# Another order of turns, score banks and projections in the attention groups of a four-layer graph transformer

## The chip, the cores and the metric

The kernel runs on one core of one Trainium2 chip. The metric is the time on the device in microseconds (us) from the first to the last instruction, as the median of several runs.

## The reference, cut to what matters

There are 1250 nodes with 512 features and 21250 edges. Four layers of a graph network run one after the other, then a graph convolution. All weights and data are fp32. One layer is:

```
y = norm(x) * (1 + cond @ s1_w + s1_b) + cond @ b1_w + b1_b
q, k, v = y @ wq + bq, y @ wk + bk, y @ wv + bv      # 4 heads of 128
attn = softmax over the edges of each source node of q[src] . k[dst]
x = x + (segment_sum(attn * v[dst], src)) @ wo + bo
y = the same kind of norm(x) with s2, b2
x = x + relu(y @ m_w1 + m_b1) @ m_w2 + m_b2
```

The kernel does the attention densely: a table `l_table` holds for each pair of nodes the logarithm of the number of edges between them (a very large negative number where there are none). So softmax over edges is a dense softmax of scores plus table row, 1250 by 1250, for each head.

## The kernel before, in words

Nodes are in NT = 10 tiles of 128 rows (the last has 98). To keep fp32 accuracy, each operand is held as a rounded part (`_hi`) and a rest (`_lo`), and each product is three matmuls (`mm3`, recorded at line 1487): hi by hi, hi by lo, lo by hi. The engines each have a program of their own, an order written out by hand, and wait for one another by counting semaphores (`wait(name, n)`); an engine never goes past a wait, so the order in which its steps are written is the order in which they run.

Attention of a layer goes head by head (h = 0 to 3), and within a head by groups g = 0 to 4 of two tiles. In a group this happens, side by side, for different tiles:

- **Scores.** Tile i needs 1250 columns of scores. They lie in PSUM over two and a half banks: even tiles in banks 0, 1 and 226 columns of bank 2, odd tiles in 286 columns of bank 2, in bank 3 and 452 columns of bank 4. `scores(i, chunks)` makes them, three matmuls for each bank. The scores of a group g are those of the two tiles of the next group.
- **mask(i)** on VectorE (line 1240) adds the table row `Lr`, takes the scores out of PSUM into `prob` and finds the row maximum; **exp(i)** on ScalarE (line 829) turns them into exponentials with their sum, and issues the DMA of a later table row; **recip(i)** on VectorE (lines 1246, 1248) makes the factor 1/sum.
- **Turns.** `turn(h, g, r)`, r = 0 to 4 (line 1703), transposes four 128 by 128 blocks of the group's two tiles into one of two PSUM banks (5 and 6 in turn). ScalarE takes them out as `PT_hi` (`pt_hi_`, line 847) and VectorE as `PT_lo` (`pt_lo_`, line 1256). A turn waits until the bank of the turn before last has been emptied by both (`pt_split`). Turns 0 and 2 are also the first to read the group's first and second tile and wait for its exp.
- **Output of a head.** `out_heads` multiplies `PT` by v, 10 tiles of three matmuls, into bank 7; ScalarE and VectorE take it out as `oT_hi` and `oT_lo` (lines 852, 1260).
- **Projection.** `project(h, g, j)` multiplies one of the two tiles of `oT` by `wo`, three matmuls of 512 columns, also into bank 7 (a few last ones go to banks 2 to 4), and `add_wo` on VectorE (line 1271) adds the result, times 1/sum, to `x`.
- **Pieces.** Weights come in pieces by DMA from the SP queue; `piece_hi` on ScalarE (line 878) and `rest` on GpSimd (lines 632, 633) split them. `pieces(h, g, r)` says after which turn a piece is due.

Bank 7 has a wait of its own, handed on from one user to the next:

```
def take_m(name, n):
    wait(*m_last[0])
    m_last[0] = (name, n)
```

`out_heads` calls `take_m("o_split", ...)` at its first tile, and `project` calls `take_m("x_added", ...)`: so each of them first waits for what the one before it in bank 7 left as its condition.

A group with g below 4 runs on TensorE as: `out_heads` of the group before (g above 0), then turn 0, two score banks, projection 0, turn 1, bank 2, turn 2, projection 1, turn 3, two score banks, turn 4, bank 2. The last group of a head (g = 4) interleaves its turns with the five chunks of q and k of the next head (`qk`), and behind it `out_heads` of that group stands in two halves between the scores of the next head's first two tiles. In the last head it is `close()` instead, which interleaves the turns with the norm of the MLP: `cond(n)` makes scale and bias rows (matmuls of `stacks_sb` by `cstack`), `center` and `norm` on VectorE (lines 1179, 1186) apply them, `turn_y` (line 1621) transposes the result, `y_hi_` and `y_lo_` (lines 806, 1191) split it, and `hidden` begins the MLP. `stats` (lines 1209, 1212) makes mean and variance of x.

Of the kernel before, what the change touches and what calls it, by code (L numbers as in the profile page):

```python
# [28 lines left out]
NT = -(-N // P)  # L29
# [4 lines left out]
H = 4  # L34
# [19 lines left out]
GROUPS = NT // 2  # L54
# [54 lines left out]
MLP1 = QKO + 3 * H  # L109
# [27 lines left out]
def build(nc, T, out):  # L137
    ctx = ExitStack()
    with ctx:
# [141 lines left out]
        S = {name: sem(name) for name in PER}  # L281
# [430 lines left out]
        def _(act):  # L712
# [84 lines left out]
            def layer(l, ahead):  # L797
# [102 lines left out]
                for h in range(H):  # L900
                    for g in range(GROUPS):
                        last, more = g == GROUPS - 1, h < H - 1
                        i = NT * h + 2 * g + 2
                        if g:
                            exp(i - 1)
                            if more or not last:
                                o_hi_(h, g - 1)
                        for r in range(5):
                            pt_hi_(h, g, r)
                            if last and not more and r == 2:  # L910
                                o_hi_(h, g - 1)
                            if g == 0 and r == 0 and h:
                                exp(i - 1)
                            if last and more:
                                qk_hi_(h + 1, r)
                            for n in pieces(h, g, r):
                                piece_hi(n)
                        if not last:
                            exp(i)
                    if h < H - 1:  # L920
                        exp(NT * (h + 1))
                        o_hi_(h, GROUPS - 1)
# [57 lines left out]
        def _(dve):  # L980
# [214 lines left out]
            def layer(l, ahead):  # L1195
# [113 lines left out]
                for h in range(H):  # L1309
                    for g in range(GROUPS):  # L1310
# [6 lines left out]
                                o_lo_(h, g - 1)  # L1317
                        elif h:
                            mask(i - 1)
                        for r in range(5):  # L1320
                            pt_lo_(h, g, r)
                            if last and not more:
                                if r == 0:
                                    center(NT)
                                if r == 1:
                                    norm(NT)
                                if r == 2:
                                    o_lo_(h, g - 1)
                            if last and more:
                                qk_lo_(h + 1, r)  # L1330
                            if g == 0 and r == 1:
                                recip(i - 1)
                            if r in (0, 2) and not (last and not more):
                                if g:
                                    add_wo(h, 2 * g - 2 + r // 2)
                                elif h:
                                    add_wo(h - 1, NT - 2 + r // 2)
                            if r == 1 and not last:
                                mask(i)
                        if not last:  # L1340
                            mask(i + 1)
                        if g and not last and not more:
                            stats(NT + 2 * g - 2)
                            stats(NT + 2 * g - 1)
                    if h < H - 1:
                        mask(NT * (h + 1))
                        recip(NT * (h + 1))
                        o_lo_(h, GROUPS - 1)
                add_wo(H - 1, NT - 4)
                center(NT + 1)  # L1350
                norm(NT + 1)
                y_lo_(NT)
                add_wo(H - 1, NT - 3)
                y_lo_(NT + 1)
# [130 lines left out]
        def _(pe):  # L1485
# [140 lines left out]
            def layer(l, ahead):  # L1626
# [48 lines left out]
                def scores(i, chunks):  # L1675
# [7 lines left out]
                                k_lo[:, lo - off:hi - off], True, True)  # L1683
                    return m

                def scores_a(h, t, part):
                    i = NT * h + t
                    if part == 0:
                        scores(i, (0, 1) if t % 2 == 0 else (3, 4))
                    else:  # L1690
                        scores(i, (2,)).then_inc(S["scores_ready"], 1)

                def turn(h, g, r):
                    n = (GROUPS * h + g) * 5 + r
# [11 lines left out]

                ORDER = (8, 9, 0, 1, 2, 3, 4, 5, 6, 7)
                FIRST, SECOND = ORDER[:5], ORDER[5:]

                def out_heads(h, g, tiles, order=ORDER):  # L1710
                    if order[0] in tiles:
# [103 lines left out]
                for h in range(H):  # L1815
                    for g in range(GROUPS):
# [8 lines left out]
                        for r in range(5):  # L1825
# [135 lines left out]
```

## Time and profile before

| what | value |
|---|---|
| time before, median of 3 runs | 1825.14 us (1821.85 to 1825.99) |
| profiled execution, span from first to last instruction | 1824.4 us |
| its own time beyond the span | not recorded apart; the median of the runs is 0.7 us above the span |
| TensorE busy | 1739.3 us (95%) |
| VectorE busy | 1211.2 us (66%) |
| ScalarE busy | 856.7 us (47%) |
| GpSimd busy | 397.9 us (22%) |
| granted TensorE clock, mean | 0.990 of full |

The page groups instructions by line of the kernel, engine and operation. `ps<-k_hi,q_hi` is a matmul that writes PSUM from these two tiles; `[0.30 <-DVE PT_lo L1256]` behind a row of the timeline means that the engine was idle for 0.30 us before it and that PT_lo of VectorE (DVE), line 1256, released it. The timeline gives for each instruction its start and its duration, both in us. Matmuls are pipelined and the end of one is modelled, so it lasts, as it is shown, beyond the start of the next; the distance from start to start is the pace. PE is TensorE, ACT ScalarE, POOL GpSimd.

### The profile page before, as it was taken

The page shows a single profiled execution, that of the slowest core. Times are in us where ns is not written, and L with a number is a line of the kernel's source. Part 1 is how long each engine was busy: PE and PEld are TensorE (multiplying, and loading weights), DVE is VectorE, ACT ScalarE, POOL GpSimd, SP SyncE. Part 2 cuts the span into 40 slices and gives each one's busy share as a digit, 9 for nine tenths or more (in the row PEclk, how much of TensorE's full clock was granted, in tenths as well). Part 3 has the DMA queues.
Part 4 walks back from the last instruction along what each step waited for, and adds up shares of the span by engine and source line. Part 5 has one row for each costly group of instructions (what it writes and reads, how often), then busy time and mean ns, then how long its engine had stood idle before and what let it go on. Part 6 is the DMA issues. An engine that isn't in the chain of part 4 may idle for free.

```text
span 1824.4 us, 28469 instructions
## 1 busy us (share of the span) xinstructions
PE 1739.3 (95%) x10800; PEld 1468.9 (81%) x10800; DVE 1211.2 (66%) x2234; ACT 856.7 (47%) x1539; POOL 397.9 (22%) x500
## 2 busy tenths in 40 slices
PE   4897999999999999999999999999999999999898
PEld 3565788888788888888878888888888888878777
DVE  7699667567755765758565576586657657675844
ACT  7685445445433544545424454454235445453221
POOL 1004301000662100103813010017421101036201
PEclk9898999999999999999999999999999999999899
DMA  3044524223210422423103242242113224240121
GB/s 128 1 132 198 179 97 130 91 97 119 81 39 16 141 81 92 136 85 120 36 23 107 77 145 88 75 136 67 34 35 130 97 85 136 91 159 12 43 94 62
DMA packets 63877, 168.48 MB, mean 92 GB/s; under 512 B 5958, under 2 KB 24251, under 8 KB 63736
## 3 DMA queue, kind: packets, MB, share of 16 engines
q10 hardware_dynamic: 23040, 102.41, 17.1%
q1 hardware_dynamic: 40700, 64.25, 10.9%
q8 instruction: 87, 1.43, 0.3%
q14 instruction: 50, 0.40, 0.1%
HBM read 145.04 MB, written 16.99 MB: 89 GB/s over the span
## 4 chain that ended last, share of the span: by engine, by line
PE 77%; DVE 11%; issue 5%; ACT 3%; POOL 1%; DMA 1%; DVEq 1%; ACTq 0%; POOLq 0%; SPq 0%
PE ps L1487 66%; PE ps L1703 9%; DVE prob L1240 2%; PE ps L1621 2%; DVE CW L1087 2%; DVE left L1054 1%; DVE PT_lo L1256 1%; ACT prob L829 1%; POOL x L637 1%; ACT PT_hi L847 1%; DMA piece<-in_L_gnn_m_w_dram 1%; PE ps L1921 1%; DVEq L1083 1%; ACT right L777 0%; DVE y L1179 0%
## 5 line engine op out<-in xcount | busy, mean ns | idle before, releaser
L847 ACT ACTIVATE PT_hi<-ps 128x512 fp32r<-128x512 f32 (+1 forms) x400 | 235.5, 589 | 244.7 <-PE ps L1703 244.6
L1256 DVE TENSOR_TENSOR PT_lo<-ps,PT_hi 128x512 fp32r<-128x512 f32 (+1 forms) x400 | 270.3, 677 | 50.8 <-ACT PT_hi L847 43.2
L829 ACT ACTIVATE prob<-prob,nmax 128x1250 f32<-128x1250 f32 x160 | 214.1, 1338 | 137.6 <-DVE nmax L1240 137.6
L1703 PE MATMUL ps<-ident,prob 128*128 128x128 f32 (+1 forms) x1600 | 245.3, 276 | 12.8 <-DVE PT_lo L1256 11.8
L1240 DVE CUSTOM_DVE_ANT_0 prob<-ps,Lr 128x1250 f32<-128x1250 f32 x160 | 232.4, 1452 | 32.0 <-PE ps L1487 30.7
L1703 PEld LDWEIGHTS ps<-ident,prob 128*128 128x128 f32 (+1 forms) x1600 | 179.5, 140 | 80.7 <-DVE PT_lo L1256 62.0
L1487 PE MATMUL ps<-PT_hi,v_hi 128*128 128x256 f32 (+1 forms) x800 | 226.7, 283 | 1.2 <-DVE PT_lo L1256 1.2
L1487 PE MATMUL ps<-PT_lo,v_hi 128*128 128x256 f32 (+1 forms) x800 | 225.0, 281 | 0.0
L1487 PE MATMUL ps<-PT_hi,v_lo 128*128 128x256 f32 (+1 forms) x800 | 224.4, 281 | 0.0
L1487 PE MATMUL ps<-yT,wqk_hi 128*128 128x512 f32 (+1 forms) x768 | 213.0, 364 | 0.0
L1487 PE MATMUL ps<-k_hi,q_hi 128*128 128x512 f32 (+2 forms) x480 | 191.5, 399 | 2.1 <-DVE k_lo L1219 2.1
L1487 PE MATMUL ps<-k_hi,q_lo 128*128 128x512 f32 (+2 forms) x480 | 169.5, 353 | 0.0
L1487 PE MATMUL ps<-k_lo,q_hi 128*128 128x512 f32 (+2 forms) x480 | 169.5, 353 | 0.0
L1487 PEld LDWEIGHTS ps<-PT_hi,v_hi 128*128 128x128 f32 x800 | 152.7, 191 | 2.5 <-issue 2.0
L633 POOL TENSOR_TENSOR wo_lo<-piece,wo_hi 128x512 fp32r<-128x512 f32 x16 | 20.4, 1275 | 612.0 <-ACT wo_hi L878 612.0
L1487 PEld LDWEIGHTS ps<-PT_lo,v_hi 128*128 128x128 f32 x800 | 152.8, 191 | 0.1
L1487 PEld LDWEIGHTS ps<-PT_hi,v_lo 128*128 128x128 f32 x800 | 152.8, 191 | 0.0
L1271 DVE SCALAR_TENSOR_TENSOR x<-ps,rnorm,x 128x512 f32<-128x512 f32 (+1 forms) x160 | 119.3, 745 | 46.5 <-PE ps L1487 45.0
L1487 PEld LDWEIGHTS ps<-yT,wqk_hi 128*128 128x128 f32 x768 | 132.1, 189 | 19.2
L1487 PE MATMUL ps<-yT,wqk_lo 128*128 128x512 f32 (+1 forms) x384 | 137.3, 358 | 0.0
L1487 PE MATMUL ps<-yT,mw_hi 128*128 128x256 f32 x640 | 118.4, 284 | 5.5 <-DVE yT L1191 5.5
L1487 PE MATMUL ps<-right,left 128*128 128x280 fp8e4 x672 | 94.0, 294 | 25.7 <-DVE CW L1087 16.1
(211 smaller groups left out, 3503.2 us busy)
## 6 DMA issues: line engine op xcount, KB each, us to landing
Lr<-l_table ACTq DMA_DIRECT2D x160, 625.0 KB, 3.9
piece<-in_L_gnn_m_w_dram SPq DMA_DIRECT2D x32, 256.0 KB, 2.8
w_table<-CW SPq DMA_DIRECT2D x5, 1250.0 KB, 7.6
prob<-w_table SPq DMA_DIRECT2D x10, 625.0 KB, 4.0
x<-in_x_dram SPq DMA_DIRECT2D x2, 2304.0 KB
CW<-CW SPq DMA_DIRECT2D x7, 625.0 KB
piece<-in_L_gnn_wo_dram SPq DMA_DIRECT2D x16, 256.0 KB, 4.9
piece<-in_L_gnn_wq_dram SPq DMA_DIRECT2D x15, 256.0 KB, 2.8
```

The lines of the kernel that those rows point to most:

```text
L633: pool.tensor_tensor(lo, raw, hi.bitcast(F32), ALU.subtract).then_inc(S["piece_split"], 1)
L637: pool.tensor_tensor(x[:, t, :], x[:, t, :], bo_rows[:], ALU.add).then_inc(S["bo_added"], 1)
L829: act.activation(buf, buf, ACT.Exp, bias=nmax[:, i % 4:i % 4 + 1], scale=-1.0, accum_out=prob[:, i % 3, N:N + 1]).then_inc(S["exped"], 1)
L847: act.activation(o, i, ACT.Copy).then_inc(S["pt_hi"], 1)
L1054: dve.tensor_tensor(left[:, n % SBUFS, 1:4].rearrange("p k b (m r) -> p (k b) m r", r=RUN), left[:, n % SBUFS, 0].rearrange("p b c -> p (b ...
L1087: dve.tensor_tensor(both, both, sums.rearrange("p k (t w) -> p k t w", w=WIN), ALU.add).then_inc(e_chain, 1)
L1240: dve.tensor_tensor_reduce(prob[:, i % 3, 0:N], ps[:, off:off + N], Lr[:, i % LBUFS, :], -1.0, BIG, ALU.add, ALU.min, nmax[:, i % 4:i % 4 ...
L1256: dve.tensor_tensor(lo, i, hi.bitcast(F32), ALU.subtract).then_inc(S["pt_split"], 1)
L1271: dve.scalar_tensor_tensor(out=x[0:n, t, :], in0=bank(wo_bank(h, t))[0:n, :], scalar=rnorm[0:n, i % 8:i % 8 + 1], in1=x[0:n, t, :], op0=AL ...
L1487: return pe.matmul(o, a, b, start=start, stop=stop)
L1621: m = pe.transpose(bank(5 + n % 2, k * P, (k + 1) * P), y[:, k * P:(k + 1) * P], ident[:])
L1703: m = pe.transpose(bank(5 + n % 2, at * P, at * P + rows), prob[0:rows, (NT * h + 2 * g + j) % 3, d * P:(d + 1) * P], ident[0:rows, 0:rows])
```

## The change

The set of instructions stays the same. What changes is the order in each engine's program, in the groups of attention with g below 4, behind the last group of a head, and in the last group of the last head.

- TensorE, usual groups: turn 0, bank 0, turn 1, bank 1, projection 0, bank 2, bank 3, turn 2, turn 3, projection 1, bank 4, turn 4, bank 2.
- ScalarE: exp of the group's first new tile stands between PT_hi 3 and PT_hi 4 (before: behind PT_hi 4); in first groups of later heads the exp of the tile before stands behind PT_hi 1 (before: behind PT_hi 0); pieces stand behind PT_hi 1 and PT_hi 4.
- VectorE: PT_lo 0, PT_lo 1, add_wo 0, mask, PT_lo 2, PT_lo 3, add_wo 1, recip (first groups), PT_lo 4, mask (before: PT_lo 0, add_wo 0, PT_lo 1, recip, mask, PT_lo 2, add_wo 1, PT_lo 3, PT_lo 4, mask).
- Behind the last group of a head, 6 tiles of `out_heads` stand ahead of the next head's first scores and 4 behind them (before 5 and 5).
- In the last group of the last head, the third MLP piece is taken behind PT_hi 4 (before: behind PT_hi 3), and on VectorE center and norm of the second tile stand ahead of an add_wo.

```diff
@@ scalar
-                        for r in range(5):
-                            pt_hi_(h, g, r)
-                            if last and not more and r == 2:
-                                o_hi_(h, g - 1)
-                            if g == 0 and r == 0 and h:
-                                exp(i - 1)
-                            if last and more:
-                                qk_hi_(h + 1, r)
-                            for n in pieces(h, g, r):
-                                piece_hi(n)
-                        if not last:
-                            exp(i)
+                        if last:
+                            for r in range(5):
+                                pt_hi_(h, g, r)
+                                if not more and r == 2:
+                                    o_hi_(h, g - 1)
+                                if more:
+                                    qk_hi_(h + 1, r)
+                                elif r < 2:
+                                    piece_hi(MLP1 + r)
+                            if not more:
+                                piece_hi(MLP1 + 2)
+                            continue
+                        pt_hi_(h, g, 0)
+                        pt_hi_(h, g, 1)
+                        if g == 0 and h:
+                            exp(i - 1)
+                        for n in pieces(h, g, 1):
+                            piece_hi(n)
+                        pt_hi_(h, g, 2)
+                        pt_hi_(h, g, 3)
+                        exp(i)
+                        pt_hi_(h, g, 4)
+                        for n in pieces(h, g, 3):
+                            piece_hi(n)
@@ vector
-                            if g == 0 and r == 1:
-                                recip(i - 1)
-                            if r in (0, 2) and not (last and not more):
-                                if g:
-                                    add_wo(h, 2 * g - 2 + r // 2)
-                                elif h:
-                                    add_wo(h - 1, NT - 2 + r // 2)
-                            if r == 1 and not last:
-                                mask(i)
-                        if not last:
-                            mask(i + 1)
...
+                        before = (h, 2 * g - 2) if g else (h - 1, NT - 2) if h else None
+                        pt_lo_(h, g, 0)
+                        pt_lo_(h, g, 1)
+                        if before:
+                            add_wo(*before)
+                        mask(i)
+                        pt_lo_(h, g, 2)
+                        pt_lo_(h, g, 3)
+                        if before:
+                            add_wo(before[0], before[1] + 1)
+                        if g == 0:
+                            recip(i - 1)
+                        pt_lo_(h, g, 4)
+                        mask(i + 1)
...
-                add_wo(H - 1, NT - 4)
                 center(NT + 1)
                 norm(NT + 1)
+                add_wo(H - 1, NT - 4)
@@ tensor
+                def score_bank(h, t, b):
+                    m = scores(NT * h + t, (b,))
+                    if b == 2:
+                        m.then_inc(S["scores_ready"], 1)
...
-                        for r in range(5):
-                            turn(h, g, r)
-                            if r == 2 and before:
-                                project(*before, 1)
-                            if last:
-                                qk(h + 1, r)
-                            elif r != 2:
-                                scores_a(h, t + r // 3, r % 3)
-                            if r == 0 and before:
-                                project(*before, 0)
...
+                        turn(h, g, 0)
+                        score_bank(h, t, 0)
+                        turn(h, g, 1)
+                        score_bank(h, t, 1)
+                        if before:
+                            project(*before, 0)
+                        score_bank(h, t, 2)
+                        score_bank(h, t + 1, 3)
+                        turn(h, g, 2)
+                        turn(h, g, 3)
+                        if before:
+                            project(*before, 1)
+                        score_bank(h, t + 1, 4)
+                        turn(h, g, 4)
+                        score_bank(h, t + 1, 2)
                     if more:
-                        out_heads(h, GROUPS - 1, FIRST)
+                        out_heads(h, GROUPS - 1, WHILE_SPLIT)
                         wait("qk_split", GROUPS * (h + 2))
                         scores_a(h + 1, 0, 0)
                         scores_a(h + 1, 0, 1)
-                        out_heads(h, GROUPS - 1, SECOND)
+                        out_heads(h, GROUPS - 1, REST)
```

## Rows read from the trace of the kernel before

**Rows 1.** The page: the span, and two groups of instructions.
```profile
span 1824.4 us, 28469 instructions
...
L829 ACT ACTIVATE prob<-prob,nmax 128x1250 f32<-128x1250 f32 x160 | 214.1, 1338 | 137.6 <-DVE nmax L1240 137.6
...
L1487 PE MATMUL ps<-k_hi,q_hi 128*128 128x512 f32 (+2 forms) x480 | 191.5, 399 | 2.1 <-DVE k_lo L1219 2.1
```

**Rows 2.** Busy by stretch: us, PE, PEld, DVE, ACT, POOL, PEclk, DMA share, GB/s.
```profile
360.10:371.09 10.99, 10.98 (x77) 9.61 (x76) 8.33 (x16) 6.42 (x12) 2.78 (x2) 1.00 0.43 153
348.48:360.10 11.62, 11.16 (x76) 9.61 (x75) 9.84 (x20) 7.36 (x12) 1.28 (x1) 1.00 0.51 168
594.91:605.59 10.68, 9.64 (x69) 8.56 (x68) 7.18 (x14) 6.50 (x12) 1.28 (x1) 1.00 0.54 174
451.43:460.79 9.36, 9.05 (x58) 7.39 (x57) 8.19 (x17) 4.95 (x10) 1.56 (x4) 1.00 0.32 98
```

**Rows 3.** The timeline of TensorE in a usual group (start, duration).
```profile
360.45 0.48 PE L1487 MATMUL ps<-k_hi,q_hi 128*128 128x512 f32 x1
...
361.24 0.40 PE L1487 MATMUL ps<-k_hi,q_hi 128*128 128x512 f32 x1
...
362.61 0.60 PE L1703 MATMUL ps<-ident,prob 128*128 128x128 f32 x4
...
366.60 0.66 PE L1703 MATMUL ps<-ident,prob 128*128 128x128 f32 x4
...
367.50 0.29 PE L1487 MATMUL ps<-PT_hi,v_hi 128*128 128x256 f32 x1
```

**Rows 4.** The timeline of VectorE and of ScalarE in the same group.
```profile
362.81 0.75 DVE L1271 SCALAR_TENSOR_TENSOR x<-ps,rnorm,x 128x512 f32<-128x512 f32 x1 [0.75 <-PE ps L1487]
363.88 0.69 DVE L1256 TENSOR_TENSOR PT_lo<-ps,PT_hi 128x512 fp32r<-128x512 f32 x1 [0.32 <-ACT PT_hi L847]
364.48 1.45 DVE L1240 CUSTOM_DVE_ANT_0 prob<-ps,Lr 128x1250 f32<-128x1250 f32 x1
...
365.86 0.69 DVE L1256 TENSOR_TENSOR PT_lo<-ps,PT_hi 128x512 fp32r<-128x512 f32 x1
366.46 0.74 DVE L1271 SCALAR_TENSOR_TENSOR x<-ps,rnorm,x 128x512 f32<-128x512 f32 x1
...
363.24 0.60 ACT L847 ACTIVATE PT_hi<-ps 128x512 fp32r<-128x512 f32 x1 [1.91 <-PE ps L1703]
```

**Rows 5.** The timeline in the first group of head 2: an exp, turn 2.
```profile
350.49 1.34 ACT L829 ACTIVATE prob<-prob,nmax 128x1250 f32<-128x1250 f32 x1 [0.76 <-DVE nmax L1240]
...
351.98 0.66 PE L1703 MATMUL ps<-ident,prob 128*128 128x128 f32 x4
```

**Rows 6.** The timeline where the output of a head waits for PT_lo 3.
```profile
458.46 1.49 DVE L1256 TENSOR_TENSOR PT_lo<-ps,PT_hi 128x512 fp32r<-128x512 f32 x2
...
459.29 0.36 PE L1487 MATMUL ps<-PT_hi,v_hi 128*128 128x256 f32 x1 [0.30 <-DVE PT_lo L1256]
```

**Rows 7.** The timeline at attention's end in layer 0, engine by engine.
```profile
459.88 1.45 DVE L1240 CUSTOM_DVE_ANT_0 prob<-ps,Lr 128x1250 f32<-128x1250 f32 x1
...
469.38 0.57 DVE L1256 TENSOR_TENSOR PT_lo<-ps,PT_hi 128x392 fp32r<-128x392 f32 x1 [1.79 <-ACT PT_hi L847]
...
468.33 0.63 ACT L878 ACTIVATE mw_hi<-piece 128x512 fp32r<-128x512 f32 x1 [1.65 <-DMA piece<-in_L_gnn_m_w_dram]
468.87 0.48 ACT L847 ACTIVATE PT_hi<-ps 128x392 fp32r<-128x392 f32 x1
...
461.48 0.59 PE L1487 MATMUL ps<-stacks_sb,cstack 100*128 100x512 bf16 x2
...
469.04 0.35 PE L1487 MATMUL ps<-PT_hi,v_hi 128*128 128x226 f32 x1
...
472.19 0.59 PE L1487 MATMUL ps<-stacks_sb,cstack 100*128 100x512 bf16 x2 [1.24 <-DVE y L1186]
```

**Rows 8.** The timeline of TensorE in layer 0: projection 0, second group.
```profile
223.15 0.47 PE L1487 MATMUL ps<-wo_hi,oT_hi 128*128 128x512 f32 x1 [1.57 <-POOL wo_lo L633]
```

More of the change, by code:

```diff
@@ L1319, in layer @@
                             mask(i - 1)
-                        for r in range(5):
[L1321 to L1330, printed above, removed]
-                            if g == 0 and r == 1:
-                                recip(i - 1)
-                            if r in (0, 2) and not (last and not more):
-                                if g:
-                                    add_wo(h, 2 * g - 2 + r // 2)
-                                elif h:
-                                    add_wo(h - 1, NT - 2 + r // 2)
-                            if r == 1 and not last:
-                                mask(i)
@@ L1340, in layer @@
-                        if not last:
-                            mask(i + 1)
-                        if g and not last and not more:
+                        if last:
+                            for r in range(5):
+                                pt_lo_(h, g, r)
+                                if not more:
+                                    if r == 0:
+                                        center(NT)
+                                    if r == 1:
+                                        norm(NT)
+                                    if r == 2:
+                                        o_lo_(h, g - 1)
+                                else:
+                                    qk_lo_(h + 1, r)
+                                    if r in (0, 2):
+                                        add_wo(h, 2 * g - 2 + r // 2)
+                            continue
@@ L1343, in layer @@
+                        pt_lo_(h, g, 4)
+                        mask(i + 1)
+                        if g and not more:
                             stats(NT + 2 * g - 2)
@@ L1684, in scores @@
                     return m
+                def score_bank(h, t, b):
+                    m = scores(NT * h + t, (b,))
+                    if b == 2:
+                        m.then_inc(S["scores_ready"], 1)
                 def scores_a(h, t, part):
[L1687 to L1691, printed above, removed]
+                    for b in ((2,) if part else (0, 1) if t % 2 == 0 else (3, 4)):
+                        score_bank(h, t, b)
                 def turn(h, g, r):
@@ L1708, in layer @@
                 FIRST, SECOND = ORDER[:5], ORDER[5:]
+                WHILE_SPLIT, REST = ORDER[:6], ORDER[6:]
                 def out_heads(h, g, tiles, order=ORDER):
@@ L1824, in layer @@
                             out_heads(h, g - 1, ORDER)
-                        for r in range(5):
-                            turn(h, g, r)
-                            if r == 2 and before:
-                                project(*before, 1)
-                            if last:
-                                qk(h + 1, r)
-                            elif r != 2:
-                                scores_a(h, t + r // 3, r % 3)
-                            if r == 0 and before:
-                                project(*before, 0)
+                        if last:
+                            for r in range(5):
+                                turn(h, g, r)
+                                if r == 2:
+                                    project(*before, 1)
+                                qk(h + 1, r)
+                                if r == 0:
+                                    project(*before, 0)
+                            continue
+                        turn(h, g, 0)
[3 more added lines that the diff above has]
+                        if before:
+                            project(*before, 0)
+                        score_bank(h, t, 2)
[3 more added lines that the diff above has]
+                        if before:
+                            project(*before, 1)
+                        score_bank(h, t + 1, 4)
+                        turn(h, g, 4)
+                        score_bank(h, t + 1, 2)
                     if more:
-                        out_heads(h, GROUPS - 1, FIRST)
+                        out_heads(h, GROUPS - 1, WHILE_SPLIT)
                         wait("qk_split", GROUPS * (h + 2))
```

## The prediction

> **What bounds the kernel now.** I read the page first (span), then the timeline of TensorE through several groups of attention, then VectorE and ScalarE in the same groups. The profiled execution's span is 1824.4 us [rows 1]; the runs shown have their median at 1825.1, so I add 0.7 to whatever the sum gives. Names: T0 to T4 are the five turns of a group, S0 to S4 the score blocks of three matmuls by bank (bank 2 is used by both tiles, S2 is the first tile's part and S2' the second's), W0 and W1 the two projections, O the 30 matmuls of probability times value. Times in a group count from its T0.
>
> A usual group takes 10.99 us, T0 to T0 (the first of [rows 2]), and 44 of the 64 groups that change are such. In it TensorE is busy 10.98 of 10.99 us, VectorE 8.33, at a granted clock of 1.00. That "busy" hides short waits, because the modelled tail of a matmul covers them: the steps from start to start say more. They are T 0.35 (360.10 to 360.45), a block of three 512-column matmuls 0.79 straight behind a turn and 0.69 elsewhere (361.24 to 362.61 is one block S and one W, 1.37), T4 with S2' 0.90 (with a wait; 0.84 without), O 3.59 (367.50 to 371.09) [rows 2, 3]. The sum without waits is about 10.6, so some 0.4 us of the 10.99 are waits of T3 and T4. A turn must wait for VectorE to have emptied the bank of the turn before last: turn to PT_hi 0.63, PT_hi to PT_lo 0.64, and in the group VectorE runs the mask (1.38 to its next instruction) ahead of the third PT_lo, which T4 waits for [rows 3, 4].
>
> The first group of heads 1 to 3 takes 11.62 us and that of head 0 10.68 [rows 2]; T2 there starts 1.49 after an exp that stands ahead of PT_hi 1 [rows 5]. So the visible waits are small, regular and of VectorE's order, not of its load.
>
> **The change in a usual group.** No instruction comes or goes; all that is priced is order. TensorE's new order is T0 S0 T1 S1 W0 S2 S3 T2 T3 W1 S4 T4 S2' O. With rows 3: T2 starts at 0.35 + 0.79 + 0.35 + 0.79 + 0.69 + 0.33 (S2, 226 columns; 0.30 in proportion and a little more) + 0.69 = 3.99. Then T3 4.34, W1 4.69, S4 (452 columns, 0.62) 5.48, T4 6.10, S2' 6.45, O could start at 6.93, and the group would end at 10.52: one join of turn to matmul less and no waits.
>
> Who is late now? VectorE's order is PT_lo 0, PT_lo 1, add 0, mask, PT_lo 2, PT_lo 3, add 1, PT_lo 4, mask. Add 0 starts 0.88 after W0, at 3.15 (W0 now starts at 2.28); before, W0 started 0.88 ahead of the 362.81 add, near 361.93. The mask starts 0.66 later at 3.81 and holds VectorE until 5.19. PT_hi 2 starts at 3.99 + 0.63 = 4.62, PT_lo 2 at 5.26, so the mask is just out of its way; T4 waits for its end, 5.95 + 0.05, and arrives at 6.10: free, by 0.1. T3's bank is ready at 3.1. These two waits are gone. **But the second add is now behind PT_lo 3.** O of the group writes bank 7, which W1 wrote, and out_heads first takes the wait on x_added of W1. PT_lo 3 starts at 5.86 (0.60 behind PT_lo 2, as 365.86 to 366.46), add 1 at 6.46, ends at 7.20 [rows 4]. The release of an O by VectorE costs 0.14 (458.46 + 0.69 = 459.15 to 459.29) and the first matmul after a wait takes 0.07 more [rows 6]. O starts at 7.34 where TensorE was ready at 6.93: 0.41 of new wait. The group is 7.34 + 0.07 + 3.59 = 11.00 against 10.99. Before, add 1 ended at 367.20 and O started at 367.50 unhindered. So what the turns gain the projection's add takes back: 0 us for the usual groups, with 0.1 either way for each of 44 as the bound (4.4 us).
>
> A rule that would have it otherwise: the Trainium skill, "Perfetto Trace Analysis", section "Identifying the Most-Contended Engine", takes the engine of highest occupancy as the bottleneck. By it only TensorE's own 10.5 would count here. The rows of the group show VectorE, at 8.33 of 10.99, setting when turns start, and I go by them.
>
> **First groups.** For heads 1 to 3 the exp of the tile is moved behind PT_hi 1 (1.14 + 0.63 + 0.60 = 2.37) and T2 may start 1.49 later, 3.86 [rows 5], ahead of its 3.99. The first mask there is finished by 2. From then on they are usual groups: 11.04 (T0 itself comes off a wait) in place of 11.62, 0.58 each, 12 of them: 7.0 us. In head 0 there is no W and no add; T2 is at 3.30, PT_lo 2 at 4.58, T4 waits until 5.32, O starts at 6.2, end 9.80 in place of 10.68: 0.88 in three layers, 2.6 us. In layer 0 W0 of the second group waits for wo_lo of GpSimd and starts at 223.15 whatever happens before [rows 8]; only what lies behind it can gain, about 0.4.
>
> **Six tiles of O ahead of the next head's scores.** The wait for k_lo is 2.1 us over 12 heads [rows 1]. One tile more of O covers it, but T0 then waits for the first exp, which depends on those same scores and comes no earlier: I take 0.6 us in all, bounds 0 and 2.1.
>
> **Attention's end.** In the last group of head 3 that has scores, the stats rows need both masks; the second mask starts at 459.88, 8.45 after the group's T0 [rows 2, 7]. Now exp stands ahead of PT_hi 4: PT_hi 3 at 5.12, exp 5.6 to 6.95, PT_hi 4 6.95, PT_lo 4 7.59, mask 8.19. The norm matmuls behind it (461.48) wait for that mask, so this group gains only 0.26, not all its waits: 1.1 us in four layers. Then the real one: the norm matmuls at 472.19 waited 1.24 for y of VectorE [rows 7]. That y came late because PT_hi 4 (468.87) stood behind a piece whose DMA it waited for (468.33), PT_lo 4 followed at 469.38, then an add, then center and norm. Now PT_hi 4 comes ahead of the piece, about 1.4 earlier, and the add (0.66) comes behind center and norm: y is ready near 470.1, before O's 15 matmuls (469.04, 1.67) end at 470.7. The start-to-start wait was 472.19 − 470.71 = 1.48, in the other three layers 1.3 to 1.4: 5.6 us. The add frees a bank for the hidden layer's matmuls, which start 1.5 later than it ends. The piece itself is bound by its DMA and moves nowhere, and SP and GpSimd take pieces in the same order as before; the wo piece of a first group is split some 2 us later, with 4 us to spare before W0.
>
> **The sum:** 0 + 7.0 + 2.6 + 0.4 + 0.6 + 1.1 + 5.6 = 17.3 us. 1824.4 − 17.3 = 1807.1, as a median 1807.8; I say **1808 us**.
>
> **Rivals.** (1) *Add 1 is not late in effect* (VectorE's steps overlap more, or PT_lo 3 comes sooner): every usual and first group then takes 10.52. That gives 44 × 0.47 + 12 × 0.5 = 26.7 more: 1781. For it: O's wait rests on a chain of six steps. Against: each step is read from rows and TensorE is 0.41 ahead. Chance 0.13. (2) *The margins of 0.1 break*: PT_lo 2 waits for the mask or T4 for PT_lo 2, and all later steps shift by 0.2; 56 groups × 0.2 = 11: 1819. For it: both margins are below 0.15. Chance 0.11. (3) *Slower: the paired turns T2 T3 lose the clock.* Eight transposes, 0.7 us, now run on end behind only one S block. If the granted clock fell to its lower level (1.2 GHz) for the pair, 0.7 us more each in 60 groups, 42 us: 1850; it turns slower from a loss of 0.3 per group. Against: 1.00 in all four stretches [rows 2] with a turn pair only 0.4 apart. Chance 0.04. The Trainium skill's "TensorE: Matmul & The Clock Gate", section "Part 4: PE-mode transpose", says that transposes don't count as busy for the clock in the same way; it speaks for this rival, and the clock of 1.00 in a stretch with five turns in 11 us is what the trace has against it.
>
> **Numbers.** My forecast has 0.72, with a range of its own of 1800 to 1815 (usual groups ±0.1 each, the boundary's 0 to 2, the end's 5.6 perhaps half). With rival 2 the range that should hold the time 8 in 10 times is 1798 to 1819. The measurement tells 0.2%, 3.7 us, from no change: faster 0.92 (forecast, rival 1, most of rival 2), same 0.04, slower 0.04.
>
> **What would show it.** Usual groups at 10.9 to 11.1 T0 to T0, with O 0.3 to 0.5 late and released by line 1271 (x); no wait of T3 or T4 there. First groups near 11.0 (heads 1 to 3) and 9.8 (head 0). At the end no wait for y at the norm matmuls. It is wrong if usual groups are at 10.5 to 10.7 or above 11.2, or if the clock is below 1.00 in attention.

## The result and the profile after

The changed kernel takes **1807.1 us** (median, 1806.8 to 1807.3); beside it on the same chip the kernel before takes 1824.8. The ratio is 0.9905, 95% interval 0.9893 to 0.9916. The forecast was 1808, range 1798 to 1819. The span of the profiled execution went from 1824.4 [rows 1] to 1805.5 us, 18.9 less; the medians differ by 17.7.

The page after, its span and three groups of instructions:

```profile
span 1805.5 us, 28469 instructions
...
L829 ACT ACTIVATE prob<-prob,nmax 128x1250 f32<-128x1250 f32 x160 | 214.5, 1341 | 204.3 <-DVE nmax L1252 204.3
...
L1506 PE MATMUL ps<-k_hi,q_hi 128*128 128x512 f32 (+2 forms) x480 | 187.1, 390 | 0.0
...
L1506 PEld LDWEIGHTS ps<-PT_hi,v_hi 128*128 128x128 f32 x800 | 152.8, 191 | 19.1 <-DVE x L1283 18.6
```

The wait for `k_lo` of [rows 1] is gone. The last row is new: the weight load of O waits 18.6 us in all for `x` of VectorE, which is add 1. The waits of TensorE's weight loads (total, times, longest), first in the kernel before, then in the changed one:

```profile
PEld ps L1703 <- DVE PT_lo L1256: 62.0, 136, 1.0
```

```profile
PEld ps L1506 <- DVE x L1283: 18.6, 60, 0.3
...
PEld ps L1724 <- DVE PT_lo L1268: 7.8, 12, 0.7
```

So 62.0 us of waits for `PT_lo` became 7.8, and 18.6 us of waits for `x` came in their place.

Busy by stretch, the columns and the order of [rows 2]: a usual group, a first group of heads 1 to 3, one of head 0, and the last group of head 3 that has scores:

```profile
358.08:369.05 10.97, 10.89 (x76) 9.78 (x75) 8.49 (x16) 6.41 (x13) 2.79 (x2) 1.00 0.50 167
347.06:358.08 11.02, 10.94 (x74) 9.80 (x75) 9.76 (x20) 7.43 (x13) 1.29 (x1) 1.00 0.52 171
590.52:600.32 9.80, 9.44 (x69) 8.54 (x68) 7.17 (x14) 6.06 (x12) 1.29 (x1) 1.00 0.52 172
448.67:457.48 8.81, 8.73 (x59) 7.63 (x58) 7.74 (x17) 4.58 (x10) 1.34 (x3) 1.00 0.40 138
```

So 10.99 became 10.97, 11.62 about 11.03, 10.68 became 9.80 and 9.36 became 8.81. The usual group from the inside; first TensorE (the row of eight matmuls is the pair T2 T3, then W1, T4 and O):

```profile
362.10 1.03 PE L1724 MATMUL ps<-ident,prob 128*128 128x128 f32 x8
362.89 0.48 PE L1506 MATMUL ps<-wo_hi,oT_hi 128*128 128x512 f32 x1
...
364.29 0.60 PE L1724 MATMUL ps<-ident,prob 128*128 128x128 f32 x4
...
365.36 0.39 PE L1506 MATMUL ps<-PT_hi,v_hi 128*128 128x256 f32 x1
365.59 0.28 PE L1506 MATMUL ps<-PT_lo,v_hi 128*128 128x256 f32 x1
```

O's weight load, VectorE and ScalarE in the same group:

```profile
365.36 0.19 PEld L1506 LDWEIGHTS ps<-PT_hi,v_hi 128*128 128x128 f32 x1 [0.31 <-DVE x L1283]
...
361.92 1.45 DVE L1252 CUSTOM_DVE_ANT_0 prob<-ps,Lr 128x1250 f32<-128x1250 f32 x1
...
363.36 1.29 DVE L1268 TENSOR_TENSOR PT_lo<-ps,PT_hi 128x512 fp32r<-128x512 f32 x2
364.57 0.74 DVE L1283 SCALAR_TENSOR_TENSOR x<-ps,rnorm,x 128x512 f32<-128x512 f32 x1
365.65 0.69 DVE L1268 TENSOR_TENSOR PT_lo<-ps,PT_hi 128x512 fp32r<-128x512 f32 x1 [0.34 <-ACT PT_hi L847]
...
362.73 1.09 ACT L847 ACTIVATE PT_hi<-ps 128x512 fp32r<-128x512 f32 x2 [1.75 <-PE ps L1724]
...
365.03 0.60 ACT L847 ACTIVATE PT_hi<-ps 128x512 fp32r<-128x512 f32 x1
```

VectorE's steps stand in a queue: mask, PT_lo 2, PT_lo 3, then add 1 from 364.57 to 365.31, and O at 365.36. T3 and T4 have no idle time ahead of them. TensorE would have been at O 0.23 sooner (7.05 after T0, by experiment 1). The granted clock is 1.00 with the eight transposes on end, so rival 3 did not come. The Trainium skill ("TensorE: Matmul & The Clock Gate", "Part 4: PE-mode transpose") says that transposes don't count as busy for the clock in the same way as other matmuls; in this kernel that cost nothing.

At attention's end in layer 0, to be held against [rows 7] (VectorE, ScalarE, TensorE):

```profile
464.93 0.57 DVE L1268 TENSOR_TENSOR PT_lo<-ps,PT_hi 128x392 fp32r<-128x392 f32 x1 [0.38 <-ACT PT_hi L847]
...
466.18 0.75 DVE L1198 SCALAR_TENSOR_TENSOR y<-y,rs,ps 128x512 f32<-128x512 f32 x1
466.85 0.75 DVE L1283 SCALAR_TENSOR_TENSOR x<-ps,rnorm,x 128x512 f32<-128x512 f32 x1
...
464.39 0.50 ACT L847 ACTIVATE PT_hi<-ps 128x392 fp32r<-128x392 f32 x1 [0.76 <-PE ps L1724]
465.15 0.63 ACT L878 ACTIVATE mw_hi<-piece 128x512 fp32r<-128x512 f32 x1 [0.26 <-DMA piece<-in_L_gnn_m_w_dram]
...
458.43 0.59 PE L1506 MATMUL ps<-stacks_sb,cstack 100*128 100x512 bf16 x2 [0.36 <-DVE nmax L1252]
...
467.73 0.61 PE L1506 MATMUL ps<-stacks_sb,cstack 100*128 100x512 bf16 x2
```

PT_hi 4 no longer stands behind the piece, y is done at 466.93 and the norm matmuls at 467.73 wait for nothing. But those at 458.43 now wait 0.36 for the second mask.

**Where the 18.9 us came from**, adding the distances from T0 to T0 in both traces (us):

| part | predicted | measured |
|---|---|---|
| 43 usual groups (the 44th is layer 0's second) | 0 | 0.8 |
| first groups, heads 1 to 3 (12) | 7.0 | 7.1 |
| first groups, head 0, layers 1 to 3 | 2.6 | 2.6 |
| layer 0, head 0, first two groups | 0.4 | 0.55 (1.09 less, then 0.54 more) |
| last groups of heads 0 to 2 (12) | 0.6 | 0.6 |
| group 3 of head 3 (4) | 1.1 | 2.3 |
| attention's end to the next layer, or to the end | 5.6 | 4.9 |
| sum | 17.3 | 18.9 |

The row of attention's end is 1.07, 0.89 and 0.99 in layers 0 to 2 and 1.92 in the last layer, where the stretch runs on to the end of the kernel. That last stretch took 209.51 here and 210.28 in another execution of the same kernel (`after_again`, experiment 5). The mean granted clock of that stretch is 0.97 in the kernel before and in `after_again`, and 0.98 here: so some 0.8 of the 18.9 us is the clock of one execution and no part of the change.

### The profile page after: what moved, and what is told of

Its sections match the earlier page's. It is cut to its first block, busy times and chain, and to the rows that moved or that the text cites. A ratio compares the mean times of both kernels' runs of the same rounds, so it can differ in the third digit from the quotient of the medians.

```text
span 1805.5 us, 28469 instructions
## 1 busy us (share of the span) xinstructions
PE 1729.4 (96%) x10800; PEld 1480.0 (82%) x10800; DVE 1218.5 (67%) x2234; ACT 852.6 (47%) x1539; POOL 398.1 (22%) x500
## 3 DMA queue, kind: packets, MB, share of 16 engines
q10 hardware_dynamic: 23040, 102.41, 17.3%
## 4 chain that ended last, share of the span: by engine, by line
PE 73%; DVE 19%; issue 3%; ACT 2%; DVEq 1%; POOL 1%; DMA 0%; ACTq 0%; POOLq 0%; SPq 0%
PE ps L1506 65%; DVE prob L1252 6%; PE ps L1724 5%; DVE PT_lo L1268 4%; DVE x L1283 2%; PE ps L1640 2%; DVE CW L1099 2%; DVE left L1066 1%; POOL x L637 1%; ACT prob L829 1%; PE ps L1957 1%; DVEq L1095 1%; ACT PT_hi L847 0%; ACT right L777 0%; DVE CW L1171 0%
## 5 line engine op out<-in xcount | busy, mean ns | idle before, releaser
L847 ACT ACTIVATE PT_hi<-ps 128x512 fp32r<-128x512 f32 (+1 forms) x400 | 228.6, 588 | 169.4 <-PE ps L1724 166.3
L1268 DVE TENSOR_TENSOR PT_lo<-ps,PT_hi 128x512 fp32r<-128x512 f32 (+1 forms) x400 | 264.6, 678 | 54.2 <-ACT PT_hi L847 52.5
L1506 PE MATMUL ps<-PT_hi,v_hi 128*128 128x256 f32 (+1 forms) x800 | 232.7, 291 | 4.7
L1724 PE MATMUL ps<-ident,prob 128*128 128x128 f32 (+1 forms) x1600 | 227.5, 271 | 5.2 <-DVE PT_lo L1268 3.4
L1724 PEld LDWEIGHTS ps<-ident,prob 128*128 128x128 f32 (+1 forms) x1600 | 189.2, 141 | 42.2 <-DVE PT_lo L1268 7.8
L1506 PE MATMUL ps<-k_hi,q_hi 128*128 128x512 f32 (+2 forms) x480 | 187.1, 390 | 0.0
L1506 PEld LDWEIGHTS ps<-PT_hi,v_hi 128*128 128x128 f32 x800 | 152.8, 191 | 19.1 <-DVE x L1283 18.6
L1283 DVE SCALAR_TENSOR_TENSOR x<-ps,rnorm,x 128x512 f32<-128x512 f32 (+1 forms) x160 | 119.3, 746 | 14.2 <-PE ps L1506 10.7
```

Source lines behind the costliest of these rows:

```text
L847: act.activation(o, i, ACT.Copy).then_inc(S["pt_hi"], 1)
L1268: dve.tensor_tensor(lo, i, hi.bitcast(F32), ALU.subtract).then_inc(S["pt_split"], 1)
L1283: dve.scalar_tensor_tensor(out=x[0:n, t, :], in0=bank(wo_bank(h, t))[0:n, :], scalar=rnorm[0:n, i % 8:i % 8 + 1], in1=x[0:n, t, :], op0=AL ...
L1506: return pe.matmul(o, a, b, start=start, stop=stop)
L1724: m = pe.transpose(bank(5 + n % 2, at * P, at * P + rows), prob[0:rows, (NT * h + 2 * g + j) % 3, d * P:(d + 1) * P], ident[0:rows, 0:rows])
```

## The experiments

Each edit starts from the changed kernel unless said otherwise. Ratios are to the kernel before, on the same chip. "Groups" are distances from T0 to T0.

**1. Is it add 1 that holds the usual group?** `add1_early` puts it one step ahead:

```diff
                         pt_lo_(h, g, 2)
-                        pt_lo_(h, g, 3)
                         if before:
                             add_wo(before[0], before[1] + 1)
+                        pt_lo_(h, g, 3)
```

> The changed kernel with VectorE's second add of a group ahead of PT_lo 3 instead of behind it. Theory (O of a usual group is held by the second add, through bank 7): the add ends near 6.6 after T0 and O starts when TensorE gets there, 7.05, not 7.28, and without the restart of 0.11; a usual group takes 10.6 to 10.7 instead of 10.97, 55 of them gain about 0.33 each, 18 us: 1789 us, ratio to the kernel before 0.980. Rival (O is held by PT_lo 3, or by TensorE's own order): PT_lo 3 comes 0.66 later, so the group stays at 10.97 or grows: 1807 us or more.

Measured: 1788.4 us, ratio 0.9798 (0.9782 to 0.9815). A usual group, then its add 1 and the start of O:

```profile
351.39:362.02 10.63, 10.63 (x76) 9.76 (x75) 8.41 (x16) 6.21 (x12) 2.78 (x2) 1.00 0.52 171
```

```profile
356.67 0.69 DVE L1268 TENSOR_TENSOR PT_lo<-ps,PT_hi 128x512 fp32r<-128x512 f32 x1
357.28 0.74 DVE L1283 SCALAR_TENSOR_TENSOR x<-ps,rnorm,x 128x512 f32<-128x512 f32 x1
357.93 0.68 DVE L1268 TENSOR_TENSOR PT_lo<-ps,PT_hi 128x512 fp32r<-128x512 f32 x1
...
358.43 0.29 PE L1506 MATMUL ps<-PT_hi,v_hi 128*128 128x256 f32 x1
```

Add 1 ends at 358.02 and O starts at 358.43, at TensorE's own pace; all 43 usual groups lie at 10.62 to 10.64. The first groups of heads 1 to 3 take 10.68 to 10.70, and those of head 0, which have no add, stay at 9.80. The theory holds: swapping two VectorE steps brings 18.7 us by the medians, about as much again as the whole change.

**2. The same wait made longer.** `add1_late` moves add 1 behind PT_lo 4 (a single run, so no interval).

> The changed kernel with VectorE's second add of a group behind PT_lo 4. Theory (O waits for that add): PT_lo 4 starts 7.57 after T0, the add at 8.17 ends at 8.91, O starts 8.96 instead of 7.28: 1.68 us longer in each of 59 groups that have projections and an O at full length, less what the next waits absorb: usual groups at 12.6 to 12.7, 1895 to 1905 us. Rival (O is held by PT_lo 3): nothing would change but the second mask, 0.66 later, which is off TensorE's path: 1807 to 1809 us.

Measured: 1951 us. O's weight load waits 2.0 us for `x`, 60 times, 120.1 in all, as the theory has it, and 26 usual and first groups take 12.65 to 12.73. But 29 take 14.1 to 14.2. The waits, two groups, and then six single microseconds inside a third (columns of [rows 2]):

```profile
PEld ps L1506 <- DVE x L1283: 120.1, 60, 2.0
```

```profile
361.89:374.61 12.72, 10.95 (x74) 9.80 (x75) 10.08 (x22) 7.54 (x13) 1.27 (x1) 1.00 0.57 181
374.61:388.76 14.15, 12.38 (x76) 11.27 (x75) 8.49 (x16) 6.42 (x11) 2.78 (x2) 0.88 0.40 138
```

```profile
656.00:657.00 1.00, 0.00 (x0) 0.00 (x0) 1.00 (x3) 0.00 (x0) 0.00 (x0) 1.00 0.83 315
657.00:658.00 1.00, 0.89 (x5) 0.89 (x6) 1.00 (x2) 0.00 (x0) 0.00 (x0) 0.74 0.08 30
658.00:659.00 1.00, 1.00 (x7) 1.00 (x6) 0.67 (x4) 0.53 (x1) 0.00 (x0) 0.50 0.00 0
659.00:660.00 1.00, 1.00 (x7) 1.00 (x7) 0.07 (x1) 0.90 (x2) 0.00 (x0) 0.50 0.60 110
660.00:661.00 1.00, 1.00 (x7) 1.00 (x7) 0.25 (x2) 0.00 (x0) 0.00 (x0) 0.55 0.88 325
661.00:662.00 1.00, 1.00 (x11) 1.00 (x10) 0.00 (x0) 0.00 (x0) 0.00 (x0) 1.00 0.50 205
```

The expectation (1895 to 1905 us) missed by some 50 us, and most of the miss is the clock: behind the empty wait the granted clock falls to 0.50 (1.2 GHz) and O takes 1.5 us more. Each of the 29 long groups has a mean granted clock of 0.88, each of the 26 others 1.00, and 29 × 1.5 = 43 us; group 3 of head 3 lost about 1 us in the same way in two layers.

**3. Whose order made the gain?** `vector_as_before` keeps TensorE's and ScalarE's new order and gives VectorE's groups the old one (PT_lo 0, add 0, PT_lo 1, recip, mask, PT_lo 2, add 1, PT_lo 3, PT_lo 4, mask).

> The changed kernel with VectorE's order in the groups as before (PT_lo 0, add 0, PT_lo 1, recip, mask, PT_lo 2, add 1, PT_lo 3, PT_lo 4, mask); TensorE and ScalarE keep the new order. Theory (the orders of TensorE and VectorE must go together): PT_lo 1 now waits for the add of W0, the mask starts at 4.5 and ends at 5.9, T4 waits for PT_lo 2 until 6.65 instead of 6.21, the add is not binding (7.24), O starts at 7.55: groups at 11.1 to 11.2, 56 x 0.17 = 9.5 us over the changed kernel: 1816 us. Rival (TensorE's order alone brought the gain): 1807 us.

Measured: 1819.1 us, ratio 0.9963 (0.9949 to 0.9978), groups 11.03, first groups 11.55 (heads 1 to 3) and 10.02 (head 0). The 5.7 us that are left of the gain lie at attention's end, which this kernel leaves as changed (3.8 us in layers 0 to 2), and in head 0, whose first groups have no add (0.66 less than before in layers 1 to 3); the usual groups are 0.04 longer than in the kernel before. So in the groups with projections TensorE's new order without VectorE's brings next to nothing.

The expectation had the mechanism, T4 waiting for PT_lo 2 and O for nothing, but not its sizes: 0.17 us was written for each of 56 groups. The 43 usual groups lose only 0.06 each against the changed kernel, the 12 first groups 0.5 each (there T4 waits 0.82, as the reciprocal too stands ahead of the mask), and group 3 of head 3 loses 0.59 in each layer. VectorE's new order with TensorE's old one was not run.

A first group of head 1, a usual group behind it, and the wait of T4 in the usual group:

```profile
660.57:672.12 11.55, 11.10 (x74) 9.68 (x75) 9.79 (x20) 7.39 (x12) 1.29 (x1) 1.00 0.49 160
672.12:683.15 11.03, 11.01 (x76) 9.66 (x75) 8.23 (x16) 6.53 (x12) 2.79 (x2) 1.00 0.48 167
```

```profile
678.67 0.42 PEld L1724 LDWEIGHTS ps<-ident,prob 128*128 128x128 f32 x4 [0.40 <-DVE PT_lo L1268]
```

**4. The place of one exp in first groups.** `first_exp_early` puts it back ahead of PT_hi 1:

```diff
                         pt_hi_(h, g, 0)
-                        pt_hi_(h, g, 1)
                         if g == 0 and h:
                             exp(i - 1)
+                        pt_hi_(h, g, 1)
```

> The changed kernel with the exp of the tile before ahead of PT_hi 1 in the first group of heads 1 to 3, as before the change. Theory (that place of the exp, not TensorE's order, would make T3 and T4 late there): exp runs 2.0 to 3.35 after T0, PT_hi 1 ends at 3.95, PT_lo 1 at 4.65, the mask starts 1.3 later, and with it PT_lo 2, T4 and the second add: first groups at 12.2 to 12.4 instead of 11.04, 12 x 1.25 = 15 us: 1822 us. Rival (the exp has slack there, the 0.58 us came from TensorE's order): 1807 us, first groups at 11.0.

Measured: 1823.6 us, ratio 0.9993 (0.9983 to 1.0004): no difference from the kernel before. The 12 first groups take 12.32 in place of 11.03, all others are unchanged. The expectation (12.2 to 12.4) held. Putting this one step back, with all else as changed, costs 16 us. One of the 12 first groups:

```profile
348.36:360.68 12.32, 11.63 (x75) 9.71 (x75) 9.61 (x21) 7.77 (x13) 1.30 (x1) 1.00 0.48 156
```

**5. The parts at attention's end and the split**, five or six runs each beside the changed kernel again (`after_again`). `end_piece_first` takes the third MLP piece ahead of PT_hi 4 as before:

```diff
-                                elif r < 2:
-                                    piece_hi(MLP1 + r)
-                            if not more:
-                                piece_hi(MLP1 + 2)
+                                elif r in (0, 1, 3):
+                                    piece_hi(MLP1 + (0, 1, 0, 2)[r])
```

`end_both_back` does that and also sets `add_wo(H - 1, NT - 4)` ahead of center and norm; `split_5_5` only has `ORDER[:5], ORDER[5:]` for the tiles of O ahead of and behind the next head's scores.

> The changed kernel itself, as the base of the three that run beside it: ratio to the kernel before 0.990, 1806 to 1808 us.

> The changed kernel with the third MLP piece ahead of PT_hi 4 again in the last group of the last head; VectorE keeps center and norm ahead of its add. Theory (PT_hi 4 stood behind a piece that waits for its DMA, and y followed it): the piece lands at the same place, PT_lo 4 comes 1.27 later, y is ready 0.5 after O's 15 matmuls end: 0.57 per layer, 2.3 us over the changed kernel (1809). Rival (the place of the add alone made y late): no change, 1807.

> The changed kernel with both edits of attention's end undone: the third piece ahead of PT_hi 4, and the add ahead of center and norm. Theory: the add's 0.66 comes on top of the 0.57, so 1.23 per layer, 4.9 us over the changed kernel (1812), as the norm matmuls wait for y by 1.2 to 1.4 again. Rival (one of the two edits is without effect also with the other undone): the same as with the piece alone.

> The changed kernel with O of a head's last group split 5 and 5 again around the next head's first scores. Theory (turn 0 is held by the exp of the tile those scores make): the wait for k_lo is back, 0.34 each, but turn 0 comes only 0.05 to 0.1 later: 0.6 to 1.2 us over the changed kernel. Rival (the wait for k_lo counts in full): 12 x 0.34 = 4.1 us more, 1811.

| kernel | us | ratio (95%) | end of layers 0, 1, 2 |
|---|---|---|---|
| after_again | 1807.5 | 0.9907 (0.9894 to 0.9921) | 133.0 |
| end_piece_first | 1808.8 | 0.9918 (0.9904 to 0.9932) | 133.6 to 133.75 |
| end_both_back | 1813.4 | 0.9932 (0.9920 to 0.9944) | 134.25 to 134.45 |
| split_5_5 | 1809.3 | 0.9908 (0.9896 to 0.9921) | 133.0 |

The intervals overlap, so the distances in the traces decide here. The norm matmuls of `end_both_back` have their wait for y back:

```profile
469.56 0.59 PE L1504 MATMUL ps<-stacks_sb,cstack 100*128 100x512 bf16 x2 [1.25 <-DVE y L1196]
```

So the piece and the add bring about 0.6 us each per layer in layers 0 to 2, as expected. The split brings nothing: with 5 and 5 the last groups take 0.45 us more in all and the first groups behind them 0.42 less. The profiled executions of the two differ by 2.7 us, of which 2.6 lie ahead of attention and in layer 0's second group. The granted clock was lower there in `split_5_5` (0.94 and 0.89 in the mean, against 0.95 and 1.00), where neither kernel has an edit of its own. That the 1.8 us between the medians are of the same kind is likely, but not shown. T0 of a first group is held by the first exp in the changed kernel (12 waits of its weight load for `prob`, 4.5 us in all), and a tile of O only fills the time in front of it.

**6. What is left at the end.** `early_and_end` is `add1_early` with turn 0's copies of the last head's last group ahead of exp and recip, the norm matmuls waiting for one mask less, and the statistics of tiles 4 and 5 later (the diff against the changed kernel is cut; add 1's swap and GpSimd's part of the statistics are left out):

```diff
@@ scalar
+                        if last and not more:
+                            pt_hi_(h, g, 0)
@@ vector
+                            if last and not more:
+                                pt_lo_(h, g, 0)
...
-                        if g and not more:
+                        if g and not more and g < 3:
...
+                stats(NT + 4)
+                stats(NT + 5)
@@ tensor
-                        wait("masked", H * NT)
+                        wait("masked", H * NT - 1)
```

> The same kernel as add1_early, as the base for the runs beside it on the same chip. A ratio of 0.980 to the kernel before, 1788 us; usual groups 10.63, first groups of heads 1 to 3 10.69.

> add1_early, and in each layer's end the last head's last group has turn 0's copies ahead of exp(39) and of the last reciprocals, the conditional's transpose waits for the mask of the tile before, and the statistics of tiles 4 and 5 come one unit later. What is left of waits there in the changed kernel is about 0.4 us at the conditional's transpose and about 0.4 us in the chain of the last turns. If they are on the path: 0.8 us less per layer, 3 to 3.5 us in all beside add1_early_again, 1785 us. If the end is held by something else (the masks of the last two tiles, the piece of the MLP): within 0.5 us of add1_early_again, 1788.

Measured: `add1_early_again` 1787.6 us, ratio 0.9799 (0.9786 to 0.9813); `early_and_end` 1784.6 us, 0.9780 (0.9767 to 0.9794). TensorE in layer 0, first of `add1_early_again`, then of `early_and_end`:

```profile
452.42 0.59 PE L1506 MATMUL ps<-stacks_sb,cstack 100*128 100x512 bf16 x2 [0.31 <-DVE nmax L1252]
456.53 0.56 PE L1724 MATMUL ps<-ident,prob 98*128 98x98 f32 x4 [0.49 <-DVE PT_lo L1268]
```

```profile
452.11 0.60 PE L1516 MATMUL ps<-stacks_sb,cstack 100*128 100x512 bf16 x2
...
456.02 0.56 PE L1734 MATMUL ps<-ident,prob 98*128 98x98 f32 x4 [0.28 <-DVE PT_lo L1273]
```

The first wait is gone and the second is 0.2 shorter; the ends of layers 0 to 2 take 132.3 to 132.35 in place of 132.9 to 133.0, a little under what was expected (0.65 per layer where 0.8 was written, 2.8 us in all four). It has the lowest time of the kernels here, 2.2% below the kernel before, though its interval overlaps that of its base.

**7. Two orders that were thought inert.** `exp_behind_turn4` puts exp of the first new tile behind PT_hi 4 again; `add1_early_turns_apart` is `add1_early` with W1 between T2 and T3.

> ScalarE's exponential behind its copy of turn 4, as in the kernel before, all else as in the changed kernel. My theory: the group is held by VectorE's add 1 ahead of its copy of turn 3, so 10.97 and 1807 us stay (within 2 us). Rival: ScalarE's order had a part in the gain by giving the score banks back earlier; then the group gets longer by 0.05 or more, over 6 us in all.

> add1_early with TensorE's projection W1 between turns 2 and 3, so that these are no pair. My theory: a pair costs about 0.08 us more for its first turn, a turn behind a matmul about as much for its join: 10.63 us per usual group stays, 1788 us (within 2 us). Rival: the pair is what costs, and the group gets 0.08 shorter, 12 us in all; or PT_lo 3 has now less time and the group gets longer by 0.1 or more.

`exp_behind_turn4`: 1806.9 us, ratio 0.9900 (0.9885 to 0.9916), usual groups 10.97 as in the changed kernel. It is inert, and the rival falls.

`add1_early_turns_apart`: 1794.6 us, ratio 0.9826 (0.9810 to 0.9842): usual groups 10.63 to 10.65 as expected, but the total missed by 7 us. Groups 2 and 3 of head 3:

```profile
436.35:447.26 10.91, 10.89 (x77) 9.64 (x76) 9.56 (x21) 5.71 (x11) 1.57 (x4) 1.00 0.38 120
447.26:456.39 9.13, 8.94 (x58) 7.51 (x57) 7.78 (x19) 5.37 (x10) 1.56 (x4) 1.00 0.45 139
```

They take 10.63 and 8.87 in `add1_early_again`. What precedes W0 in the first of them, and the norm matmuls of the end:

```profile
438.25 0.42 DVE L1272 TENSOR_TENSOR oT_lo<-ps,oT_hi 128x256 fp32r<-128x256 f32 x1
...
438.81 0.47 PE L1506 MATMUL ps<-wo_hi,oT_hi 128*128 128x512 f32 x1
...
457.94 0.59 PE L1506 MATMUL ps<-stacks_sb,cstack 100*128 100x512 bf16 x2 [0.95 <-DVE nmax L1252]
```

The cause is one of slack. T3 comes 0.7 us later, and behind PT_hi 3 stand exp and PT_hi 4 on ScalarE, then PT_lo 4 and the second mask on VectorE. In usual groups nobody waits for that mask. In head 3 the statistics follow it on VectorE, and so `oT_lo` ends at 438.67 and W0 starts 0.14 after it, 0.97 after S1 in place of 0.78, and takes 0.08 more for the restart; at the end the matmuls wait 0.95 for the mask in place of 0.31. That is 0.56 us in the two groups and 0.6 at the end of each layer, some 4.6 us in four layers. The profiled executions differ by 10.2 us, more than the medians; of the rest 2.7 lies ahead of attention and 1.6 in layer 0's second group, first here, then in `add1_early_again`:

```profile
219.76:234.44 14.68, 12.45 (x76) 10.84 (x75) 9.42 (x16) 5.79 (x12) 7.33 (x6) 0.88 0.46 142
217.07:230.19 13.12, 10.88 (x76) 9.68 (x75) 10.55 (x16) 6.33 (x12) 7.34 (x6) 1.00 0.48 160
```

In that group W0 waits some 2.2 us for GpSimd's split of wo, and in this execution the granted clock fell behind the wait (0.88 in the mean), in the other it stayed at 1.00. Ahead of attention too the mean clock was lower here, 0.93 against 0.95. The two stretches are in no edit of this kernel.

## Why the prediction was right, and where it was off

**The usual group: right, by its chain.** PT_lo 2 and 3, add 1 and O came in the order worked out, and O started 7.28 after T0 where 7.34 was written. T2 started at 4.02 for 3.99, PT_lo 2 at 5.28 for 5.26. Three sizes inside were off. The release of O by VectorE's x took 0.05, not 0.14 (365.31 to 365.36). The restart cost 0.11, not 0.07: O takes 3.70 from start to start, and 3.59 where nothing is waited for (experiment 1). They nearly cancel: 10.97 for 11.00. And TensorE is ready at 7.05, not at 6.93 as written, mostly because the first turn of the pair lasts 0.435 to the next one's start and not 0.35. That also sets what the wait costs: rival 1 priced its absence at 10.52, `add1_early` measured 10.63.

**First groups: right.** 11.02 to 11.04 and 9.80 for 11.04 and 9.80. Experiments 3 and 4 show that both VectorE's order and, in heads 1 to 3, the place of exp are needed.

**The split: the term was mis-sized.** 0.6 us was written for six tiles ahead of the scores; alone it is 0 (experiment 5). The 0.6 that the last groups did gain agrees with it by luck: the first groups behind them lose 0.4 of it. The row on `k_lo` showed a wait that could be covered, but behind it T0 waits for exp in any case, and that was the lower bound of the term.

**Head 3 and the end: right in mechanism, shared out wrongly.** Group 3 was said to gain 0.26, since the norm matmuls wait for its mask. It gained 0.55, and the wait for the mask then showed as 0.36 in the part behind. Of the end's 5.6, 4.9 came. In layers 0 to 2 it was 1.0 each where 1.4 was written, since the wait for the mask took 0.36 of it back; the last layer's 1.92 brought the sum up, and some 0.8 of that is the clock of one execution. Undoing both steps costs 1.3 us per layer in layers 0 to 2 (4.65 in all four stretches, 6.0 by the medians). The two terms together: 6.7 predicted, 7.2 measured.

**The total: in part by luck.** The span fell by 18.9 where 17.3 was summed up. The forecast then added 0.7 to the span to get a run's time, but the profiled run lay 1.8 above its span (1807.31 against 1805.5). Some 0.8 of the 18.9 is the clock of one execution. The errors of the sum and of the 0.7 work against each other, so 1808 met 1807.1 closer than the sum met the span.

**Rivals.** Rival 2 did not come: PT_lo 2 began the moment the mask was done (363.36) and T4 waited for nothing. Its margins were really that thin, and held. Rival 1, that add 1 is not late, did not come either; experiment 1 makes it come by one swap, and the kernel then takes 1788 us where the rival was priced at 1781.

**The rule against which the rows were set.** "Perfetto Trace Analysis" of the Trainium skill ("Identifying the Most-Contended Engine") takes the engine of highest occupancy for the bottleneck. That is TensorE in both kernels, busy 10.89 of 10.97 us and 10.63 of 10.63, and the traces agree. What the prediction set against it holds as well: in the changed kernel VectorE, busy 8.49 of 10.97 us, holds TensorE up by its order alone, 0.34 us in each usual group. The same page's "Optimization Strategy" says to find the gaps on the bounding engine and the instruction that signals the semaphore waited on; followed on the row of O's weight load, it names add 1, and this trace agrees by 18.6 us of waits and the 19 us that experiment 1 gave.

## What to carry to other kernels

When a change takes waits away by a new order, list what each engine then does between two fixed points and look for the step that moved back: here the projection's add fell behind a copy, and a shared bank turned that into TensorE's next wait. A gain that vanishes in the steady group and shows only in the first ones is a sign of such a step, and it may be one swap away. And an order that is inert in the usual case should be counted again where the slack is used up, as in the last head here.

## What the runs showed of the hardware that was not expected

- TensorE's clock fell after an empty wait of 2.0 us per group (experiment 2): granted 1.00 while it was idle, 0.74 in the microsecond in which it began again, 0.50 (1.2 GHz), 0.50 and 0.55 in the next three, then 1.00 again. That happened in 29 of the 55 usual and first groups and not in the other 26, though each had the same wait; which ones it takes stays open, and this is one execution. The same happened in layer 0's second group, where W0 waits 2.1 to 2.3 us for `wo_lo` in each kernel named here: in `add1_early_turns_apart`, `split_5_5` and `exp_behind_turn4` the group's mean clock was 0.88 to 0.89 and it took 14.7 to 15.0 us, in `after`, `after_again`, `add1_early` and `add1_early_again` 1.00 and 13.1 to 13.5. With O's wait of 0.31 or with none the clock was 1.00.
- Of two turns on end the first takes 0.435 to the start of the next and the second 0.356, where a turn ahead of a block of scores takes 0.355 and the block 0.08 to 0.1 more for the join. So pairing two turns saves nothing on TensorE: 10.63 with the pair, 10.64 without.
